# Bias rows by broadcast transfers instead of TensorE products, a two-quarter order of the near values, and a second norm split over VectorE and GpSimd

## The chip, the cores and the metric

The kernel runs on all 8 cores of one Trainium2 chip, each with its own 256 of the 2048 tokens; the cores never exchange data. The metric is device time in microseconds of the slowest core: 48.75 us as the median of three runs before the change. Below, P is a moment at which GpSimd begins the far products and E one at which ScalarE begins the exponential of the far scores; both are defined again where they are used.

## The reference, cut to what matters

One transformer block: a plain layer norm of x, then attention and a mixture of experts side by side on the normed x, summed with x.

```python
xn = _layernorm(x)                      # (1, 2048, 128)
x  = x + _block(xn, ...) + _L0_ffn_ref(xn, ...)

# _block: xn1 = _ln(xn)*g+b; q, k, v = split(xn1 @ qkv_w + qkv_b); 16 heads of 8
# 38 offsets: 0..32 and 48, 64, 96, 128, 192
scores = stack([einsum('bhnd,bhnd->bhn', q, shift(k, delta)) for delta in OFFSETS]) * scale + pos_bias
alpha  = softmax(where(n < delta, -inf, scores))
out    = sum(alpha[..., i, None] * shift(v, delta))
x      = x + (flat * sigmoid(xn1 @ gate_w + gate_b)) @ out_w + out_b
return x + gelu(_ln(x)*g2+b2 @ fc1_w + fc1_b) @ fc2_w + fc2_b

# _L0_ffn_ref: 8 experts, top 2 by softmax of the router logits
gu  = einsum('th,ehf->tef', flat, gate_up_proj) + gate_up_bias
act = (clip(up) + 1) * min(gate, 7) * sigmoid(1.702 * min(gate, 7))
out = sum over experts of w * (act @ down_proj + down_bias)
```

## The kernel before

Each core holds two tiles of 128 own tokens and two tiles of halo (the 256 tokens ahead of them). Every engine's program is one straight list written out by hand; engines meet only in semaphores, and each engine takes its list in order, so the order of the lines is the schedule. Nothing is planned at run time.

**Front.** Norm, transposes, then the products for queries and keys. `keys_values(p)` (L786) puts keys and values of two 128-token tiles into one PSUM bank, with tokens on partitions. The bias of the keys comes by a TensorE product ahead of them: `add_row` (L746) multiplies 40 rows of ones with `bias_row`. Its row 0 is the bias in a shortened float, row 32 the remainder. For that GpSimd fetches the raw row by its own queue and clears `bias_row` (L240 to L242), ScalarE copies it (L382), and GpSimd subtracts (L261), which sets `bias_done`; TensorE waits for it (L895) ahead of the first `keys_values`. ScalarE empties the banks into `kvf` (`far_evac`, L395), in between other work. When both are out, SyncE issues six transfers within SBUF (L212, L214) which lay shifted copies of keys and values for the far offsets into `kvf`.

**Near attention (offsets 0 to 32).** Blocks of 32 queries against windows of 64 keys. Four banks are filled ahead by ScalarE with the band of position biases (`band_out`, L357); in the first block of the bank 0 VectorE adds a starting mask (L557, `start_done`). `scores(b)` adds products on top; VectorE takes maxima (L563), shifts (L568) and, after ScalarE's exponential (L419), transposes 32x32 (L574). `near_values(b)` (L879) multiplies with values into `O_NEAR`; each product writes one quarter of 32 partitions, and the loop stays on one quarter for eight products before it goes on to the next.

**Far attention (5 offsets).** `q_out` (L441) empties the queries, bias included, with the scale applied. GpSimd multiplies queries and shifted keys (`far_scores`, L301; L305), once for each tile; VectorE sums over the 8 channels of a head (L633). GpSimd also makes masked copies of the near maxima (L331), which `maxima_to_tokens` (L869) moves to tokens. VectorE joins both maxima (L644), ScalarE takes the exponential `expo` (L462), and the far values follow on VectorE (tile 1) and GpSimd (tile 0, L309).

**Experts.** `experts_in(e)` makes gate and up products; ScalarE evaluates both (L424, L430); VectorE (or GpSimd for experts 0 and 1) clips up (L579, L338), VectorE multiplies the two (`times_gate`, L589), GpSimd multiplies with the router weight (`times_weight`, L323), `experts_out(e)` (L858) sums all experts in one bank.

**End.** After the attention's output product: x1 (L707), statistics (L711, L714), ScalarE's square root (L471), the inverse (L719), `z2` for both tiles on VectorE (L723), two transposes (L943), scale and shift by VectorE for tile 0 (L727) and by ScalarE for tile 1 (L475), the first feed-forward product (L951), gelu (L479), experts 6 and 7 of `experts_out`, the second product (L960), the last sum (L739) and the store.

## Time and profile before

| | |
|---|---|
| three runs, us | 48.53, 48.75, 48.88 (median 48.75) |
| profiled execution, us | 48.99 |
| its spans, core 0 to 7, us | 47.1, 45.3, 44.8, 46.2, 44.9, 46.2, 46.3, 45.9 |
| around the slowest span, us | 1.89 (48.99 less 47.1) |
| busy on core 0, us | TensorE 39.8, VectorE 32.0, ScalarE 28.9, GpSimd 26.1 |
| mean granted TensorE clock | 0.964 on core 0, 0.961 on core 6, 0.996 or more elsewhere |

A span runs from the first to the last instruction of a core. The reported time is that of the slowest core, so what a change does to a core of 44.8 us is not seen until the slower ones have gone below it. Clock 1.00 is 2.4 GHz, 0.50 is 1.2 GHz.

### The profile page before, as it was taken

Reading aid. Unit: us, or ns where it says so; the run is one execution under the profiler, and the core shown is the slowest. Engines: PE = TensorE matmul, PEld = TensorE weight load, DVE = VectorE, ACT = ScalarE, POOL = GpSimd, SP = SyncE. Lnnn points to the kernel's source line nnn. Section 1 sums busy time; section 2 is a strip of 40 time slices with the busy share of each in tenths; the row PEclk is TensorE's granted clock in tenths of the full one; section 3 lists DMA queues with packets and bytes.
Section 4 is the critical chain, followed back from the end, with each engine's and each line's share of the span. In section 5 each row is a group of like instructions: output and inputs, shape, how many; then the busy total and the mean of one; then the engine's idle time right before and its main releaser. Section 6 shows DMA issues by size and latency. Waiting matters only on the chain.

```text
span 47.1 us, 1045 instructions; the slowest of 8 cores (44.8 to 47.1 us)
## 1 busy us (share of the span) xinstructions
PE 39.8 (85%) x363; PEld 28.4 (60%) x363; DVE 32.0 (68%) x91; ACT 28.9 (61%) x62; POOL 26.1 (55%) x47
## 2 busy tenths in 40 slices
PE   0999895729999999996899999999999837999900
PEld 0333144319788859692898798678792404889800
DVE  2005974994440499899899789999999999603220
ACT  0560409999907945939962569997798395392000
POOL 1990009289738980309998839980969755340000
PEclk9999999999755899999999999999999999999999
DMA  0399499979995098910000299500000000000011
GB/s 0 50 301 115 121 260 189 153 184 414 406 377 195 12 210 245 270 46 14 0 7 7 70 275 327 230 10 0 0 0 0 7 0 0 0 0 14 0 56 56
DMA packets 3654, 5.44 MB, mean 115 GB/s; under 512 B 560, under 2 KB 2752, under 8 KB 3648
## 3 DMA queue, kind: packets, MB, share of 16 engines
q1 hardware_dynamic: 3184, 5.02, 39.6%
q10 hardware_dynamic: 432, 0.34, 2.5%
q8 instruction: 3, 0.05, 0.4%
q14 instruction: 3, 0.02, 0.2%
q0 software_dynamic: 32, 0.00, 0.0%
HBM read 4.31 MB, written 0.14 MB: 94 GB/s over the span
## 4 chain that ended last, share of the span: by engine, by line
PE 58%; DMA 12%; DVE 9%; ACT 7%; issue 4%; POOL 2%; SPq 1%; ACTq 0%
PE ps L847 14%; DMA wa<-in_w_first 12%; PE ps L813 9%; PE ps L888 8%; PE ps L792 7%; PE ps L951 4%; PE ps L960 4%; ACT vbd L438 3%; DVE th L589 3%; PE ps L860 3%; DVE z L723 2%; PE ps L747 2%; PE ps L830 2%; POOL bias_row L261 2%; PE ps L803 1%
## 5 line engine op out<-in xcount | busy, mean ns | idle before, releaser
L323 POOL TENSOR_TENSOR act_w<-th,w_rep 128x256 f32<-128x256 f32 x8 | 6.2, 786 | 3.7 <-DVE th L589 3.7
L847 PE MATMUL ps<-xn_t,gu 128*128 128x256 f32 x32 | 8.1, 392 | 0.0
L847 PEld LDWEIGHTS ps<-xn_t,gu 128*128 128x128 f32 x32 | 5.7, 189 | 1.0 <-ACT up L430 0.3
L752 PE MATMUL ps<-warm 128*128 128x512 bf16 x12 | 5.0, 587 | 1.2 <-DVE warm L497 1.2
L430 ACT ACTIVATE up<-ps,up_bias 128x256 f32<-128x256 f32 x8 | 3.8, 479 | 2.1 <-PE ps L847 2.1
L860 PE MATMUL ps<-act_w,down_sb 128*128 128x256 f32 x16 | 4.7, 399 | 0.3 <-POOL act_w L323 0.2
L813 PE MATMUL ps<-kbd,qm 128*128 128x256 f32 x16 | 4.6, 436 | 0.0
L563 DVE TENSOR_REDUCE nmax<-ps 128x8 f32<-128x512 f32 x4 | 2.7, 682 | 2.7 <-PE ps L813 2.6
L888 PE MATMUL ps<-vbd,prob_t 128*32 128x36 f32 x128 | 3.9, 199 | 0.5 <-ACT vbd L438 0.5
L589 DVE SCALAR_TENSOR_TENSOR th<-th,up 128x256 f32<-128x256 f32 x8 | 4.1, 546 | 0.1
L888 PEld LDWEIGHTS ps<-vbd,prob_t 128*32 128x32 f32 x128 | 3.7, 112 | 0.8 <-ACT vbd L438 0.8
L813 PEld LDWEIGHTS ps<-kbd,qm 128*128 128x128 f32 x16 | 3.7, 236 | 0.7
L305 POOL TENSOR_TENSOR prod<-q_tok,kvf 128x640 f32<-128x640 f32 x2 | 3.1, 1546 | 1.2 <-DMA kvf<-kvf 1.2
L860 PEld LDWEIGHTS ps<-act_w,down_sb 128*128 128x128 f32 x16 | 2.7, 189 | 1.7 <-POOL act_w L323 1.5
L424 ACT ACTIVATE th<-ps,wa 128x256 f32<-128x256 f32 x8 | 3.6, 477 | 0.0
L752 PEld LDWEIGHTS ps<-warm 128*128 128x128 bf16 x12 | 1.5, 134 | 3.5 <-issue 1.7
L792 PE MATMUL ps<-wa,h_t 128*128 128x256 f32 x8 | 3.2, 540 | 0.0
L419 ACT ACTIVATE prob<-prob 128x512 f32<-128x512 f32 x4 | 2.4, 626 | 1.2 <-DVE prob L568 1.1
L574 DVE STREAM_TRANSPOSE prob_t<-prob 128x512 f32<-128x512 f32 x4 | 2.8, 702 | 0.2 <-ACT prob L419 0.2
L568 DVE TENSOR_TENSOR prob<-ps,nmax 128x512 f32<-128x512 f32 x4 | 2.7, 677 | 0.0
L509 DVE BATCH_NORM_STATS2 stats<-xo 128x6 f32<-128x128 f32 x2 | 0.5, 284 | 2.9 <-DMA xo<-in_x_own 2.9
L338 POOL TENSOR_SCALAR up<-up 128x256 f32<-128x256 f32 x2 | 2.1, 1066 | 0.4 <-ACT up L430 0.4
(143 smaller groups left out, 84.5 us busy)
## 6 DMA issues: line engine op xcount, KB each, us to landing
gu<-in_gate_up SPq DMA_DIRECT2D x2, 512.0 KB, 8.9
w_rep<-w_rows SPq DMA_DIRECT2D x2, 512.0 KB, 5.1
kvf<-kvf SPq DMA_DIRECT2D x3, 192.0 KB, 3.0
down_sb<-in_down SPq DMA_DIRECT2D x1, 512.0 KB, 10.0
fc_sb<-in_fc SPq DMA_DIRECT2D x2, 256.0 KB, 7.2
wa<-in_w_first SPq DMA_DIRECT2D x1, 211.0 KB, 5.8
cl<-in_late_consts SPq DMA_DIRECT2D x1, 196.0 KB, 5.7
xo<-in_x_own SPq DMA_DIRECT2D x1, 192.0 KB, 3.3
```

The costliest lines, as they stand in the source:

```text
L305: P.tensor_tensor(heads_prod[:, t], q_tok[:, t, :].rearrange("p (h d) -> p h d", d=HD).unsqueeze(1).to_broadcast([128, NFAR, HEADS, HD]), ...
L323: P.tensor_tensor(act_w[:, e, :], th[:, e, :], w_rep[:, e, :], ALU.mult).then_inc(S["act_done"], 1)
L424: A.activation(th[:, e, :], bank(B_GU[e % len(B_GU)], 0, OWN), ACT.Gelu_apprx_sigmoid, bias=col(C_GU + 2 * e)).then_inc(S["th_done"], 1)
L430: A.activation(up[:, e, :], bank(B_GU[e % len(B_GU)], OWN, 2 * OWN), ACT.Identity, bias=up_bias[:, e:e + 1]).then_inc(S["u_done"], 1)
L574: V.transpose(prob_t[:, SC_BLOCKS * b:SC_BLOCKS * b + SC_BLOCKS].rearrange("p s g w -> p (s g w)"), prob[:, b, :]).then_inc(S["probt_done" ...
L589: V.scalar_tensor_tensor(out=th[:, e, :], in0=th[:, e, :], scalar=TOP, in1=up[:, e, :], op0=ALU.min, op1=ALU.mult).then_inc(S["gu_act"], 1)
L752: last = E.matmul(bank(b), warm[:, 0:128], warm[:], start=True, stop=True, skip_group_check=True)
L792: last = E.matmul(bank(B_FAR[p], 2 * D * i, 2 * D * i + 2 * D), h_t[:, 128 * k:128 * k + 128], wa[:, D:3 * D], start=False, stop=True, ski ...
L813: last = E.matmul(sc[b][:, i].rearrange("p g w -> p (g w)"), qm[:, s].rearrange("p j r -> p (j r)"), kbd[:, :, BLOCK * s:BLOCK * s + WINDO ...
L847: last = E.matmul(bank(B_GU[e % len(B_GU)], OWN * half, OWN * half + OWN), gu[:, e, INNER * half:INNER * half + INNER], xn_t[:], start=Tru ...
L860: return E.matmul(bank(B_ACC, 0, OWN), down_sb[:, e, :], act_w[:, e, :], start=False, stop=(e == EXPERTS - 1), skip_group_check=True)
L888: last = E.matmul(O_NEAR[32 * g:32 * g + 32, t, VB * hg:VB * hg + VB], prob_t[:, s, hg, BLOCK * half:BLOCK * half + BLOCK], vbd[:, s + hal ...
```

## The change

1. **Bias of keys and queries.** `add_row`, `ones`, `bias_row`, its fetch, copy and subtraction and all waits on `bias_done` go. In their place two transfers on SyncE's queue lay the bias rows, broadcast over 128 partitions, into `kv_row[:, 0:128]` (behind `wa`, ahead of `wr`) and `q_row` (behind `cl`). GpSimd clears the value half of `kv_row`. `far_evac` moves from ScalarE to VectorE, which adds `kv_row` as it empties the bank; it stands behind the last masked queries and ahead of the router logits. The queries' bias is added by GpSimd: scale the row, then add it to `q_tok` (two more GpSimd instructions ahead of the far products).
2. **Order on TensorE at the front.** `keys_values(0)`, `keys_values(1)`, then the logits (before: the logits between the two).
3. **First band.** The start mask is now in the transferred constants: `ca` holds two blocks of 256 columns (512 in place of 288), `band_out(0)` copies them as they are, and L557 goes.
4. **Near values.** The loop over blocks is innermost, so that consecutive products go to two different quarters in turn. `maxima_to_tokens` comes after `near_values(3)`, no longer ahead of `near_values(2)`.
5. **Far products.** GpSimd makes the masked maxima between `far_scores(0)` and `far_scores(1)`.
6. **End.** On VectorE: clip 5, gate 5, inverse, `z2` of tile 0, clip 6, gate 6 (before: clip 5, clip 6, inverse, gate 5, both tiles of `z2`, gate 6). `z2` of tile 1 is made by GpSimd, behind the weights of experts 0 to 4 and ahead of those of 5 to 7. `experts_out(5)` moves from behind the two transposes to behind the first feed-forward product.

```diff
@@ sync
                 sp.dma_start(wa[:], w_first).then_inc(S["wa_in"], 16)
+                sp.dma_start(kv_row[:, 0:D], key_row.to_broadcast([128, D])).then_inc(S["krow_in"], 16)
                 sp.dma_start(wr[:], router).then_inc(S["wr_in"], 16)
                 sp.dma_start(wg[:], w_gate).then_inc(S["wg_in"], 16)
                 sp.dma_start(cl[:], late_consts).then_inc(S["cl_in"], 16)
+                sp.dma_start(q_row[:], query_row.to_broadcast([128, D])).then_inc(S["qrow_in"], 16)
@@ gpsimd
-                pool.dma_start(row_raw[:], row).then_inc(S["row_in"], 16)
-                P.memset(bias_row[:].bitcast(fp32), 0.0).then_inc(S["bias_zero"], 1)
-                P.memset(ones[:].bitcast(fp32), 1.0)
+                P.memset(kv_row[:, D:], 0.0).then_inc(S["row_zero"], 1)
...
-                pool.wait_ge(S["row_hi"], 1)
-                pool.wait_ge(S["bias_zero"], 1)
-                P.tensor_tensor(bias_row[32:33, :], row_raw[:], bias_row[0:1, :].bitcast(fp32), ALU.subtract
-                                ).then_inc(S["bias_done"], 1)
...
-                for t in range(OWN_TILES):
-                    far_scores(t)
+                pool.wait_ge(S["qrow_in"], 16)
+                link(P.tensor_scalar(q_row_s[:], q_row[:], SCALE, None, ALU.mult))
+                pool.wait_ge(S["q_copied"], 1)
+                P.tensor_tensor(q_tok[:], q_tok[:], q_row_s[:].unsqueeze(1).to_broadcast([128, OWN_TILES, D]), ALU.add
+                                ).then_inc(S["qtok_done"], 1)
+                far_scores(0)
...
                                 ).then_inc(S["nmask_done"], 1)
+                far_scores(1)
...
-                for e in range(EXPERTS):
+                for e in range(5):
+                    times_weight(e)
+                pool.wait_ge(S["stats2"], 1)
+                pool.wait_ge(S["rs2_done"], 1)
+                P.tensor_scalar(z2[:, 1, :], x1[:, 1, :], mv[:, 1, 0:1], rs[:, 0, 1:2], ALU.subtract, ALU.mult
+                                ).then_inc(S["z2_pool"], 1)
+                for e in range(5, EXPERTS):
                     times_weight(e)
@@ scalar
-                A.copy(bias_row[0:1, :], row_raw[:]).then_inc(S["row_hi"], 1)
...
-                def far_evac(p):
-                    act.wait_ge(S["far_ps"], p + 1)
-                    A.copy(kvf[:, 8 * p:8 * p + 5:4].rearrange("p s k n -> p s (k n)"),
-                           bank(B_FAR[p]).rearrange("p (s n) -> p s n", s=2)).then_inc(S["far_ev"], 1)
@@ vector
-                dve.wait_ge(S["band_done"], 1)
-                V.tensor_tensor(sc[0][:, 0, :, 0:BLOCK], sc[0][:, 0, :, 0:BLOCK],
-                                ca[:, A_START:A_START + BLOCK].unsqueeze(1).to_broadcast([128, HG, BLOCK]), ALU.add
-                                ).then_inc(S["start_done"], 1)
+                def far_evac(p):
+                    dve.wait_ge(S["far_ps"], p + 1)
+                    V.tensor_tensor(kvf[:, 8 * p:8 * p + 5:4].rearrange("p s k n -> p s (k n)"),
+                                    bank(B_FAR[p]).rearrange("p (s n) -> p s n", s=2),
+                                    kv_row[:].unsqueeze(1).to_broadcast([128, 2, 2 * D]), ALU.add).then_inc(S["far_ev"], 1)
+                dve.wait_ge(S["krow_in"], 16)
+                dve.wait_ge(S["row_zero"], 1)
+                far_evac(0)
+                far_evac(1)
...
                 clip(5)
-                clip(6)
+                times_gate(5)
                 dve.wait_ge(S["sd2_done"], 1)
                 V.reciprocal(rs[:, 0, 0:OWN_TILES], sd[:, 0, 0:OWN_TILES]).then_inc(S["rs2_done"], 1)
-                times_gate(5)
                 dve.wait_ge(S["rs2_done"], 1)
-                for t in range(OWN_TILES):
-                    V.tensor_scalar(z2[:, t, :], x1[:, t, :], mv[:, t, 0:1], rs[:, 0, t:t + 1], ALU.subtract, ALU.mult
-                                    ).then_inc(S["z2_done"], 1)
+                V.tensor_scalar(z2[:, 0, :], x1[:, 0, :], mv[:, 0, 0:1], rs[:, 0, 0:1], ALU.subtract, ALU.mult
+                                ).then_inc(S["z2_done"], 1)
+                clip(6)
                 times_gate(6)
@@ tensor
-                    for s in range(SC_BLOCKS * b, SC_BLOCKS * b + SC_BLOCKS):
-                        g, t = s % 4, s // 4
-                        for hg in range(HG):
-                            for half in range(2):
+                    for hg in range(HG):
+                        for half in range(2):
+                            for s in range(SC_BLOCKS * b, SC_BLOCKS * b + SC_BLOCKS):
+                                g, t = s % 4, s // 4
...
-                pe.wait_ge(S["bias_done"], 1)
                 keys_values(0)
+                keys_values(1)
                 logits()
-                keys_values(1)
...
-                maxima_to_tokens()
                 near_values(2)
                 near_values(3)
+                maxima_to_tokens()
...
-                pe.wait_ge(S["z2_done"], OWN_TILES)
-                for t in range(OWN_TILES):
+                for t, name in enumerate(("z2_done", "z2_pool")):
+                    pe.wait_ge(S[name], 1)
                     E.transpose(bank(B_Z2[t], 0, 128), z2[:, t, :], ident).then_inc(S["z2_tr"], 1)
-                experts_out(5)
...
-                for e in range(6, EXPERTS):
+                for e in range(5, EXPERTS):
                     last = experts_out(e)
```

## Rows read from the trace of the kernel before

**Rows 1.** The cores: span and mean granted TensorE clock.

```profile
core 0: 47.1 us, clock 0.964
```

**Rows 2.** Timeline of core 0: start, duration, instruction, idle time before it and its releaser.

```profile
18.47 0.62 SPq L214 DMA_DIRECT2D kvf<-kvf  x1
...
21.17 3.06 POOL L305 TENSOR_TENSOR prod<-q_tok,kvf 128x640 f32<-128x640 f32 x2 [1.22 <-DMA kvf<-kvf]
...
26.32 0.32 PE L875 MATMUL ps<-nmax_m,cl 128*32 128x16 f32 x16
...
27.46 0.36 ACT L462 ACTIVATE expo<-expo 128x192 f32<-128x192 f32 x1 [0.56 <-DVE expo L647]
```

**Rows 3.** Timeline of core 3, 20.9 to 27 us.

```profile
20.91 3.05 POOL L305 TENSOR_TENSOR prod<-q_tok,kvf 128x640 f32<-128x640 f32 x2 [3.31 <-DMA kvf<-kvf]
...
23.92 0.41 POOL L331 TENSOR_TENSOR nmax_m<-nmax,wa 128x128 f32<-128x128 f32 x1
...
24.49 0.90 DVE L633 TENSOR_REDUCE sfar<-prod 128x80 f32<-128x720 f32 x1 [0.41 <-issue]
...
26.57 0.36 ACT L462 ACTIVATE expo<-expo 128x192 f32<-128x192 f32 x1 [2.04 <-DVE expo L647]
```

**Rows 4.** Timeline of core 2, where GpSimd begins the far products.

```profile
19.47 3.07 POOL L305 TENSOR_TENSOR prod<-q_tok,kvf 128x640 f32<-128x640 f32 x2 [2.02 <-DMA kvf<-kvf]
```

**Rows 5.** Core 0 by stretches: length, busy by engine, granted clock, DMA share, GB/s.

```profile
14.00:15.00 1.00, 1.00 (x3) 0.76 (x3) 0.00 (x0) 0.58 (x2) 0.84 (x3) 0.50 0.71 265
```

**Rows 6.** Timeline of core 3, the front and the shift transfers.

```profile
9.60 0.38 PE L747 MATMUL ps<-bias_row,ones 40*128 40x256 f32 x1 [0.86 <-POOL bias_row L261]
...
9.74 0.73 DVE L543 TENSOR_SCALAR qm<-ps,wa,q_scale 128x128 f32<-128x128 f32 x2
...
13.41 0.73 SPq L212 DMA_DIRECT2D kvf<-kvf  x1
...
16.82 0.62 SPq L214 DMA_DIRECT2D kvf<-kvf  x1
```

**Rows 7.** Core 3 by stretches, for the last two columns: DMA share, GB/s.

```profile
10.00:14.00 4.00, 4.00 (x20) 3.49 (x21) 2.19 (x10) 3.48 (x10) 2.86 (x9) 1.00 1.00 383
...
18.00:20.00 2.00, 1.64 (x45) 1.10 (x34) 2.00 (x4) 1.47 (x4) 0.00 (x0) 1.00 0.59 129
```

**Rows 8.** The page's DMA queue of SyncE: packets, MB, share of 16 engines.

```profile
q1 hardware_dynamic: 3184, 5.02, 39.6%
```

**Rows 9.** Timeline of core 0: products into quarters, and GpSimd's normed tiles.

```profile
7.69 0.88 POOL L255 TENSOR_SCALAR xn<-xo,rs,xn_shift 128x128 f32<-128x128 f32 x2
...
19.89 0.83 PE L830 MATMUL ps<-wa,h_t 128*32 128x32 f32 x72
...
20.36 0.65 DVE L568 TENSOR_TENSOR prob<-ps,nmax 128x512 f32<-128x512 f32 x1
...
22.50 1.96 PE L888 MATMUL ps<-vbd,prob_t 128*32 128x36 f32 x64 [0.51 <-ACT vbd L438]
```

**Rows 10.** Timeline of core 0, the second norm.

```profile
33.98 2.15 DVE L589 SCALAR_TENSOR_TENSOR th<-th,up 128x256 f32<-128x256 f32 x3
...
38.07 1.00 DVE L723 TENSOR_SCALAR z<-x,mv,rs 128x128 f32<-128x128 f32 x2
38.23 0.76 POOL L323 TENSOR_TENSOR act_w<-th,w_rep 128x256 f32<-128x256 f32 x1 [0.83 <-DVE th L589]
...
38.99 0.41 DVE L589 SCALAR_TENSOR_TENSOR th<-th,up 128x256 f32<-128x256 f32 x1
...
39.49 0.41 DVE L727 TENSOR_SCALAR h_t<-ps,wa 128x128 f32<-128x128 f32 x1
```

**Rows 11.** The chain that ended last, core 0, its end: start, duration.

```profile
40.16 1.97 PE ps L951 x8
42.13 0.86 PE ps L860 x4
42.99 1.80 PE ps L960 x16
```

61 lines of the change are left out of this document (24 added, 37 removed).

## The prediction

> **What bounds the kernel now.** I read the cores first. The time is that of the slowest, and the spans lie between 44.8 and 47.1 us; core 0 at 47.1 us has a granted clock of 0.964 [rows 1], core 3 comes to 46.2 us at full clock (table above). Then I took the timeline of several cores and looked for the point from which they all run alike. It is the exponential of the far scores (E): it starts at 27.46 us on core 0 [rows 2], at 26.57 on core 3 [rows 3]. Span less E is 19.64 and 19.63 us, and on the six other cores it lies between 19.5 and 19.8. So everything behind E is one fixed tail of 19.6 us, and what tells the cores apart is how early they come to E.
>
> What E waits for is in the same rows. On core 3 GpSimd stands idle 3.31 us for the last shift transfer and begins the far products at P = 20.91; VectorE's second sum starts 3.58 us later, E 5.66 us after P [rows 3]. Core 0 has P = 21.17, but E is 6.29 us behind it: TensorE had come to the masked maxima only at 26.32 [rows 2]. It was late because its clock stood at 0.50 (1.2 GHz), in the stretch from 12.3 to 15.6 us [rows 5]. So there are two ways to be late: the **kvf way** (transfers, far products, sums) and the **TensorE way** (scores, near values, maxima), the second only where the clock had fallen. In the tail VectorE is busy nearly without a gap until the statistics; from the first feed-forward product on it is TensorE's, 1.97 + 0.86 + 1.80 us [rows 11].
>
> **The front.** TensorE waited for the bias row before its first `keys_values`, 0.86 us on core 3 [rows 6], and three bias products of some 0.3 us each go too. With both `keys_values` together and at once, the second is out at about 10.9 us on core 3. But the emptying now stands on VectorE behind the masked queries, which end at 9.74 + 0.73 = 10.47 [rows 6]. One such pass should cost what its 512-wide one costs, 0.65 us [rows 9]: 10.5 + 2 x 0.65 = 11.8. The first shift transfer is then issued at about 11.8 in place of 13.41, the last at 15.2 in place of 16.82 [rows 6]: **1.6 us earlier**. The price on VectorE is 1.3 us ahead of the logits; the start mask (0.3) and 0.7 us of waiting for scores go, so the near maxima begin some 0.3 us earlier, not 1.6. ScalarE loses a small copy and two passes of 0.6 us, and its head values come about 0.7 us earlier.
>
> **The transfers.** This is the disputed cost. Landing of the last transfer comes 20.91 - 16.82 = 4.1 us after its issue on core 3 [rows 3, 6], though 21.17 - 18.47 = 2.7 on core 0, which issues it when the loads are long in [rows 2]. The 16 engines are full from 10 to 14 us at 383 GB/s, and still at 0.59 from 18 to 20 [rows 7]. An earlier issue therefore gains only if there is room. The change also adds load ahead of these transfers: two broadcasts of 128 packets of 512 B, and 112 KB more for `ca`. Lower bound of a broadcast: 64 KB at 383 GB/s, 0.17 us. Upper bound: by packets, as 3184 took 39.6% of 47.1 us [rows 8], 5.9 ns each or 0.75 us. I take 0.35 (they are short packets, but the mean packet of that row carries three times as much), and 0.4 us for `ca` (0.3 at 383 GB/s). Together **1.1 us**, bounds 0.6 to 2.1. Room for it: about 0.4 us of gaps before 10 us, and the gaps of 14 to 20 us, of which an earlier start can fill some 1.0. So -1.0 + 1.1 - 0.4 = -0.3: **P = 20.6** on the worst core. Bounds: all of the 1.6 and the 2.7 us latency would give 17.9, but GpSimd must first make the gate, the scaled row (0.3) and the sum (0.7, the size of its 128x256 sums), and is ready at 18.6; at the other end 20.91 + 0.9 = 21.8. The two new GpSimd instructions cost nothing while P lies behind 18.6; without that cover they would cost 1.1. `wa` and the gate weights land later too: `wa` by up to 0.3 us, behind which the transposes wait on some cores, and I let that stand within the bounds.
>
> **From P to E.** GpSimd's masked maxima (0.41) now lie between the far products, which delays the second by 0.4 to 0.5. Before, they lay behind it; and the second sum started not at the product's end (P + 3.05) but at P + 3.58, after the maxima [rows 3]. If the sum had really waited for the product's true end, it starts 0.1 us later than now. If it waits for whatever GpSimd does next, that is now a clip of 1.06 us, and it starts 1.1 us later; a gain is possible only if the maxima were irrelevant and slow, which the order excludes. I take 0.1, since the first sum does start while the next product runs. So E = P + 5.66 + 0.1.
>
> **The near values.** 64 products within one quarter take 1.96 us, 30 ns each; the head values, over four quarters in turn, 72 in 0.83 us, 11.5 ns [rows 9]. Two quarters should give 15 to 20 ns, about 0.8 us less for each pair of calls, between 0 and 1.2. `maxima_to_tokens` moves behind two of these calls, and the fourth waits for a VectorE transpose behind the first sum (P + 3.2), so the maxima are at tokens by about P + 4.3, ahead of the need at P + 5.0. The TensorE way thus gets about 2 us shorter (1.2 at the front, 0.9 of bias products, 0.8 at the first pair, less what VectorE holds back), and core 0 with its fallen clock stops being the slowest. Between E and the statistics nothing is removed from VectorE: 0.
>
> **The end.** Before, both tiles of `z2` took 1.00 us on VectorE, beside a GpSimd product of 0.76 us, then gate 6 and the scale of tile 0 at 39.49 [rows 10]. Now one tile goes to GpSimd at 0.44 us (0.88 for two [rows 9]), parallel to VectorE's 0.29. But clip 6 (0.28) and gate 6 (0.41 alone, 0.72 beside GpSimd [rows 10]) still precede the scale of tile 0. I get 38.4 + 0.45 + 0.7 = 39.5, the same start as before, and tile 1 about 0.2 earlier: the first feed-forward product gains 0.1. Bounds -0.4 (no collisions) to +0.6. `experts_out(5)` ran in the shadow of the scale; behind the feed-forward product it costs 0.86 / 2 = **0.43 us** on TensorE, as the second product follows it at once [rows 11]. The weights of experts 5 to 7 queue behind GpSimd's new wait, but are needed only after 42 us; behind TensorE's new wait for tile 1 stands the whole rest of its list, which is why I count fc1 from the later of the two tiles. `experts_in(0)` now waits for the copied queries, not for the biased ones: nothing. Tail: 19.63 + 0.35 = **20.0**.
>
> One rule bears on this, and the sum does without it. In the rows a gate beside GpSimd's product takes 0.72 in place of 0.41 us, but three gates and three products overlap within 2.4 us. The Trainium skill (SBUF — State Buffer, "Who interferes with whom") has the shared port pair locked for a whole instruction, so that the other engine fully blocks. Three pairs in 2.4 us speak against a full block, the second `z2` tile, which ends with GpSimd's product, for it.
>
> **The sum.** 20.6 + 5.66 + 0.1 + 20.0 = 46.4 us of span on the worst core, + 1.89 around it = 48.2 us. Against the profiled 48.99 this is 0.7 less; the profiled execution lies 0.24 above the median of 48.75, against which it is 0.5 us or 1.1% less.
>
> **The rivals.**
> - *The transfers land early.* There is more room than I count: P = 19.2. Then VectorE's own near chain (third transpose out at about 21.1) sets E at 24.9 to 25.1: 25.0 + 20.0 + 1.9 = **47.0**. For it: core 2 begins the far products at 19.47 already [rows 4]. Against it: all cores would have to, and 1.1 us of load is added.
> - *The second sum waits for the clip.* 48.2 + 1.0 x 0.7 (some of it hidden) = **48.9**, no change.
> - *The added load lands them later (slower).* Place: SyncE's queue between `wa` and the expert weights. Every byte and packet added there delays the shift transfers once the gaps are full; it decides when the added time exceeds 1.4 us plus the gain. With 2.1 us, P = 21.6: 48.2 + 1.0 = **49.2**. For it: share 1.00 from 10 to 14 us [rows 7].
> - *The end gets longer.* VectorE's clip 6 and gate 6 both blocked: 38.3 + 0.44 + 0.28 + 0.76 + 0.41 puts the scale at 40.2, fc1 0.6 later: 48.8. If besides TensorE, now idler between 26 and 28 us and before fc1, drops to 1.2 GHz there, 4.6 us of its chain stretch by up to 2: **49.5**.
> - *The change doesn't do what it says* (quarters in turn no faster): the TensorE way keeps 1 us of its gain, which is enough; no other time.
>
> **How the numbers follow.** A measurement of this kernel tells about 1% from no change. Chances: forecast 0.38 (47.8 to 48.6, half of it beyond 1% faster), early landing 0.19, clip 0.15, added load 0.13, end 0.15. Faster by over 1%: 0.19 + 0.19 + 0.04 = 0.42. Within 1%: 0.18 + 0.11 + 0.03 = 0.32. Slower: 0.02 + 0.11 + 0.13 = 0.26. For 8 in 10 the range runs from the early landing to the added load: 47.0 to 49.3.
>
> **What would show it.** First shift transfer at about 11.8 us; P between 20 and 21 on the worst core, and landing 3.5 to 5 us behind the last issue; span less E at 20.0; second sum at P + 3.7; 64 near products in about 1.1 us; fc1 at the same distance from the statistics, fc2 0.4 later. I am wrong if P moves by more than 1 us, if the sum waits for the clip, or if the clock falls in the tail.

## The result, and the profile after

The changed kernel takes 55.44 us (54.93 to 57.32, 4 runs) beside 48.81 us (48.53 to 49.11, 4 runs) for the kernel before: ratio 1.128, 95% interval 1.119 to 1.137. It is 6.6 us slower, where 48.2 us was forecast and 47.0 to 49.3 given as the range. The profiled execution took 55.12 us. Where an experiment below stands without a ratio, the lower clock on part of the chip left too few comparable runs, and I use medians and single cores.

First the cores, as in [rows 1].

```profile
core 0: 53.3 us, clock 0.904
...
core 2: 51.1 us, clock 0.933
...
core 6: 49.8 us, clock 0.966
```

Every core is longer, the best one (core 6, 49.8) by 2.7 us against the worst of before, 47.1. Next the same two marks as in the prediction, P (GpSimd begins the far products) and E (the exponential of the far scores). Timeline of core 0, answering to [rows 2, 3]:

```profile
17.00 0.63 SPq L216 DMA_DIRECT2D kvf<-kvf  x1
...
20.12 1.14 PE L878 MATMUL ps<-vbd,prob_t 128*32 128x36 f32 x64 [0.51 <-ACT vbd L433]
...
25.80 1.53 POOL L297 TENSOR_TENSOR prod<-q_tok,kvf 128x640 f32<-128x640 f32 x1 [1.33 <-DMA kvf<-kvf]
...
29.31 0.90 DVE L633 TENSOR_REDUCE sfar<-prod 128x80 f32<-128x720 f32 x1 [0.34 <-POOL prod L297]
...
31.39 0.36 ACT L457 ACTIVATE expo<-expo 128x192 f32<-128x192 f32 x1 [7.69 <-DVE expo L647]
```

P went from 21.17 to 25.80 (+4.6), E from 27.46 to 31.39 (+3.9), and the span less E from 19.64 to 53.3 - 31.39 = 21.9 (+2.3). On this core 3.9 + 2.3 = 6.2 us is the whole difference of the spans. So there are two losses, one ahead of P and one in the tail.

**Ahead of P.** The last shift transfer was issued at 17.00, earlier than core 0's 18.47 before, and yet landed 8.65 us after its issue, where it had taken 2.5 (the prediction's 2.7 runs on to P; by that measure it is 8.8 now). Who arrives how late is in the list of DMA issues (KB each, median us from issue to landing), after:

```profile
q1 hardware_dynamic: 3472, 5.15, 40.8%
...
gu<-in_gate_up SPq DMA_DIRECT2D x2, 512.0 KB, 13.0
...
kvf<-kvf SPq DMA_DIRECT2D x3, 192.0 KB, 7.0
...
cl<-in_late_consts SPq DMA_DIRECT2D x1, 196.0 KB, 10.0
...
kv_row<-in_key_row SPq DMA_DIRECT2D x1, 64.0 KB, 8.7
```

and before:

```profile
gu<-in_gate_up SPq DMA_DIRECT2D x2, 512.0 KB, 8.9
...
kvf<-kvf SPq DMA_DIRECT2D x3, 192.0 KB, 3.0
...
cl<-in_late_consts SPq DMA_DIRECT2D x1, 196.0 KB, 5.7
```

These take some 4 us longer from issue to landing: 4.3 for `cl`, 4.1 for `gu`, 4.0 for the shift transfers. The queue's share of engine time hardly grew (40.8%, against 39.6% in [rows 8]); as time it grew by 3.1 us, from 18.7 (39.6% of 47.1 us) to 21.7 (40.8% of 53.3 us). The stretches (length, busy by engine, granted clock, DMA share, GB/s) show what the engines did meanwhile. After, core 0:

```profile
6.00:7.00 1.00, 1.00 (x6) 0.47 (x5) 0.88 (x6) 0.00 (x0) 0.00 (x0) 1.00 0.80 75
7.00:8.00 1.00, 0.37 (x3) 0.21 (x3) 0.54 (x1) 0.80 (x2) 0.66 (x3) 1.00 0.82 17
8.00:9.00 1.00, 1.00 (x7) 0.81 (x8) 0.54 (x2) 1.00 (x1) 0.91 (x3) 1.00 0.90 58
```

Before, core 0:

```profile
7.00:8.00 1.00, 0.49 (x3) 0.33 (x4) 0.54 (x1) 0.98 (x2) 0.83 (x3) 1.00 1.06 186
```

The last two columns must be read together: at a share of 0.80 to 0.90 the engines moved 17 to 75 GB/s; in the same microsecond of before, from 7 to 8, it was 186 in place of 17. On this core they were occupied and carried next to nothing. On core 1 of the same execution the low stretch comes from 8 to 10 us, 20 and 16 GB/s, and there the share is 0.06 and 0.08: what the two have in common is the low rate, not the share. This is where the bias rows come in. There is a second effect on the issuing side. SyncE after, core 0:

```profile
6.32 2.83 SPq L201 DMA_DIRECT2D down_sb<-in_down  x1
...
12.64 0.71 SPq L206 DMA_DIRECT2D fc_sb<-in_fc  x1
13.40 0.74 SPq L214 DMA_DIRECT2D kvf<-kvf  x1
```

and before:

```profile
4.01 1.92 SPq L199 DMA_DIRECT2D down_sb<-in_down  x1
...
8.74 0.74 SPq L204 DMA_DIRECT2D fc_sb<-in_fc  x1
```

SyncE was still issuing loads until 13.35, though VectorE had emptied both banks by 12.25 (10.97 + 1.28, below). So the first shift transfer left at 13.4 and not at the 11.8 of the prediction. The two passes of VectorE, core 0, forecast at 2 x 0.65 from [rows 9]:

```profile
10.97 1.28 DVE L552 TENSOR_TENSOR kvf<-ps,kv_row 128x512 f32<-128x512 f32 x2
```

**In the tail.** Core 0 from the second norm to the feed-forward products, answering to [rows 10]:

```profile
42.18 0.35 DVE L721 TENSOR_SCALAR z<-x,mv,rs 128x128 f32<-128x128 f32 x1
42.33 1.00 POOL L343 TENSOR_SCALAR z<-x,mv,rs 128x128 f32<-128x128 f32 x1 [0.94 <-DVE rs L719]
42.44 0.29 DVE L579 TENSOR_SCALAR up<-up 128x256 f32<-128x256 f32 x1
...
43.17 0.41 DVE L726 TENSOR_SCALAR h_t<-ps,wa 128x128 f32<-128x128 f32 x1
...
43.38 0.33 PE L932 MATMUL ps<-xo,z 128*128 128x128 f32 x1 [0.47 <-POOL z L343]
...
43.74 0.46 ACT L470 ACTIVATE h_t<-ps,wa 128x128 f32<-128x128 f32 x1 [0.74 <-PE ps L932]
```

and the end of its chain of waits, answering to [rows 11]:

```profile
44.30 3.00 PE ps L939 x8
47.31 1.94 PE ps L850 x6
49.25 1.80 PE ps L948 x16
```

GpSimd's tile took 1.00 us, not 0.44. From the statistics to the first feed-forward product it is now 3.29 us (3.14 before). The eight products then took 3.00 in place of 1.97, and the expert products 1.94 for three experts in place of 0.86 for two. At full clock three would be 0.86 x 1.5 = 1.29. The granted clock was 0.50 from 46 to 48 us. On cores 2 and 6, where it stayed up in the feed-forward products, the tail is 20.25 and 20.20; on the six others 21.7 to 22.0. Before, it did not fall in the feed-forward products on any core. It had also been at 0.50 once before in the changed kernel, from 28 to 34 us on core 0, and around E on the two good cores too. Their tails show that this earlier fall cost the tail next to nothing.

### The profile page after: what moved, and what is told of

Its sections match the earlier page's. It is cut to its first block, busy times and chain, and to the rows that moved or that the text cites. A ratio compares the mean times of both kernels' runs of the same rounds, so it can differ in the third digit from the quotient of the medians.

```text
span 53.3 us, 1036 instructions; the slowest of 8 cores (49.8 to 53.3 us)
## 1 busy us (share of the span) xinstructions
PE 40.0 (75%) x360; PEld 28.2 (53%) x360; DVE 32.8 (62%) x91; ACT 27.6 (52%) x59; POOL 26.5 (50%) x47
## 3 DMA queue, kind: packets, MB, share of 16 engines
q1 hardware_dynamic: 3472, 5.15, 40.8%
## 4 chain that ended last, share of the span: by engine, by line
PE 31%; SPq 29%; DMA 16%; DVE 9%; POOL 5%; issue 3%; ACT 1%; DVEq 0%; POOLq 0%
DMA kvf<-kvf 16%; PE ps L837 12%; PE ps L939 6%; SPq L201 5%; SPq L214 4%; PE ps L850 4%; SPq L200 3%; PE ps L948 3%; DVE th L589 3%; POOL prod L297 3%; SPq L216 3%; SPq L202 2%; PE ps L878 2%; POOL z L343 2%; PE ps L846 2%
## 5 line engine op out<-in xcount | busy, mean ns | idle before, releaser
L837 PE MATMUL ps<-xn_t,gu 128*128 128x256 f32 x32 | 9.9, 458 | 0.0
L837 PEld LDWEIGHTS ps<-xn_t,gu 128*128 128x128 f32 x32 | 6.8, 225 | 1.6 <-ACT up L425 0.5
L878 PE MATMUL ps<-vbd,prob_t 128*32 128x36 f32 x128 | 3.2, 214 | 5.5 <-DVE prob_t L574 4.1
L878 PEld LDWEIGHTS ps<-vbd,prob_t 128*32 128x32 f32 x128 | 2.8, 124 | 6.3 <-DVE prob_t L574 4.2
L633 DVE TENSOR_REDUCE sfar<-prod 128x80 f32<-128x720 f32 x2 | 1.8, 903 | 6.0 <-POOL prod L297 6.0
L803 PE MATMUL ps<-kbd,qm 128*128 128x256 f32 x16 | 3.9, 389 | 1.1 <-ACT ps L369 1.1
L850 PEld LDWEIGHTS ps<-act_w,down_sb 128*128 128x128 f32 x16 | 3.4, 230 | 1.9 <-POOL act_w L315 1.3
L803 PEld LDWEIGHTS ps<-kbd,qm 128*128 128x128 f32 x16 | 2.9, 190 | 1.6 <-ACT qm L398 1.3
L939 PE MATMUL ps<-h_t,fc_sb 128*128 128x256 f32 x8 | 3.0, 541 | 0.6 <-ACT h_t L470 0.6
L285 POOL TENSOR_TENSOR base<-xt_sb,xn_t 128x256 f32<-128x256 f32 x1 | 0.7, 731 | 4.3 <-DMA xt_sb<-in_xt 4.3
```

What stands on the lines that cost most here:

```text
L803: last = E.matmul(sc[b][:, i].rearrange("p g w -> p (g w)"), qm[:, s].rearrange("p j r -> p (j r)"), kbd[:, :, BLOCK * s:BLOCK * s + WINDO ...
L837: last = E.matmul(bank(B_GU[e % len(B_GU)], OWN * half, OWN * half + OWN), gu[:, e, INNER * half:INNER * half + INNER], xn_t[:], start=Tru ...
L850: return E.matmul(bank(B_ACC, 0, OWN), down_sb[:, e, :], act_w[:, e, :], start=False, stop=(e == EXPERTS - 1), skip_group_check=True)
L878: last = E.matmul(O_NEAR[32 * g:32 * g + 32, t, VB * hg:VB * hg + VB], prob_t[:, s, hg, BLOCK * half:BLOCK * half + BLOCK], vbd[:, s + hal ...
L939: E.matmul(bank(B_FC1[f], 0, OWN), fc1_sb[:, 128 * f:128 * f + 128], h2_t[:], start=True, stop=True).then_inc(S["fc1_ps"], 1)
```

## The experiments

All on eight cores. A median stands beside that of the kernel before on the same chip at the time: 48.33 us for `rows_apart`, `before_broadcasts`, `before_rows_apart` and `rows_in_late`; 48.86 for `late_old_end`, `late_loads_behind`, `before_new_end` and `before_near_order`; 48.31 for `late_behind_old_end`, `before_loads_behind`, `before_copies_8` and `before_expert5_late`; 48.25 for `before_norm_split`, `late_shift_held` and `late_behind_norm_split`.

**1. The bias rows.** Three runs with the two broadcasts put apart. `rows_apart` is the changed kernel with 128 copies of each row in HBM, so that each partition fetches its own:

```diff
-                sp.dma_start(kv_row[:, 0:D], key_row.to_broadcast([128, D])).then_inc(S["krow_in"], 16)
+                sp.dma_start(kv_row[:, 0:D], key_row).then_inc(S["krow_in"], 16)
...
-        "key_row": qkv_b[None, D:2 * D], "query_row": qkv_b[None, 0:D],
+        "key_row": rows(qkv_b[D:2 * D]), "query_row": rows(qkv_b[0:D]),
```

> The changed kernel, but both bias rows lie 128 times in HBM and each partition fetches its own copy: same bytes, same number of 512 B packets, same place in the queue. Theory (one address): what is slow is that 128 packets fetch the same 512 B of HBM. Then the far products begin at 19.5 to 21.5 us on the slowest core (25.8 with the broadcasts), and the time is 47.5 to 49.5 us. Rival (load): the packets and bytes as such are too many; then nothing changes, 54.5 to 56 us.

Measured: 53.02 us (50.85 to 53.44), no ratio. P 20.4 to 22.9 on the eight cores, 23.7 to 25.8 in the changed kernel. So P moved by about 3 us as the theory says, but the time met neither account. P is still up to 1.4 us later than expected, and the new end is still in: the tail is 20.2 on three cores, 21.6 to 22.0 on four and 23.1 on the slowest.

`before_broadcasts` is the kernel before, with the two broadcasts added at the same places of SyncE's queue; nothing reads them:

```diff
                 sp.dma_start(wa[:], w_first).then_inc(S["wa_in"], 16)
+                sp.dma_start(kv_row[:], key_row.to_broadcast([128, D])).then_inc(S["krow_in"], 16)
...
                 sp.dma_start(cl[:], late_consts).then_inc(S["cl_in"], 16)
+                sp.dma_start(q_row[:], query_row.to_broadcast([128, D])).then_inc(S["qrow_in"], 16)
```

> The kernel before, with nothing changed but the two broadcast transfers added at the places in SyncE's queue where the change has them; their tiles are read by nothing. Theory (one address) and the rival (load) both expect the far products 3 to 5 us later than before and 52 to 54.5 us. A third account, that the earlier emptying makes the shift transfers collide with the loads and the broadcasts matter little, expects 48.5 to 49.5 us.

Measured: 53.74 us (52.88 to 55.76), no ratio, 5.4 us above the kernel before, and 4.6 us above it in its fastest run. On cores 3 and 4 the last shift transfer is issued when it was before (16.9 and 17.0, against 16.8 and 16.7), and P still comes 4.1 and 3.9 us later. Core 0 by stretches (the last two columns are DMA share and GB/s), and the landing of shift transfers:

```profile
7.00:8.00 1.00, 0.43 (x4) 0.46 (x5) 0.49 (x1) 0.98 (x2) 0.90 (x4) 1.00 0.06 19
```

```profile
kvf<-kvf SPq DMA_DIRECT2D x3, 192.0 KB, 7.5
```

`before_rows_apart` adds the same bytes at the same places from 128 copies in HBM:

```diff
+                sp.dma_start(kv_row[:], key_row).then_inc(S["krow_in"], 16)
...
+                sp.dma_start(q_row[:], query_row).then_inc(S["qrow_in"], 16)
```

> The kernel before with the same two additional transfers, but from 128 copies in HBM, again read by nothing. Theory (one address): up to 0.6 us more than before, 48.8 to 49.5 us. Rival (load): as with the broadcasts, 52 to 54.5 us.

Measured: 49.22 us, ratio 1.018 (1.009 to 1.026). The same stretch and landing:

```profile
7.00:8.00 1.00, 0.66 (x5) 0.69 (x6) 0.63 (x2) 0.98 (x2) 0.95 (x3) 1.00 0.70 126
```

```profile
kvf<-kvf SPq DMA_DIRECT2D x3, 192.0 KB, 3.8
```

In the first of the two the engines moved 19 GB/s, here at a share of 0.06, so slow packets need not show as a high share. Same number and size of packets (3942 in both), same bytes, same places: 5.4 us against 0.9. SyncE is held up too. It had issued its last load by 15.45 us on core 0 of the first and by 9.68 on core 0 of the second, with the same list of transfers (11.0 to 15.5 and 9.2 to 10.7 over the eight cores):

```profile
14.80 0.65 SPq L208 DMA_DIRECT2D fc_sb<-in_fc  x1
```

```profile
8.97 0.71 SPq L208 DMA_DIRECT2D fc_sb<-in_fc  x1
```

So it is neither the packets nor the bytes. What differs is that all 128 packets of a broadcast fetch one row of 512 B. `before_copies_8` stands between the two, with 8 copies, each fetched 16 times:

```diff
+                sp.dma_start(kv_row[:], key_row.unsqueeze(1).to_broadcast([8, 16, D])).then_inc(S["krow_in"], 16)
+                sp.dma_start(q_row[:], query_row.unsqueeze(1).to_broadcast([8, 16, D])).then_inc(S["qrow_in"], 16)
...
+        "key_row": np.tile(qkv_b[None, D:2 * D], (8, 1)), "query_row": np.tile(qkv_b[None, 0:D], (8, 1)),
```

> The kernel before with both bias rows added to unread tiles from 8 copies in HBM, each fetched 16 times, in place of one copy fetched 128 times. Theory (packets on one address queue up): the cost falls with the number of fetches for each address, so little is left, 48.8 to 50.0 us. Rival (any broadcast source is slow, whatever its address): as with one copy, 52.5 to 54.5 us.

Measured: 49.91 us, ratio 1.033 (1.025 to 1.042), the shift transfers landing after 5.0 us. With 128, 16 and 1 fetches of an address the kernel loses 5.4, 1.6 and 0.9 us; the intervals of the last two just touch. The run with 8 copies is a broadcast in the program as well, so the form of the transfer is not what costs.

Nor is every broadcast of one row slow. The kernel has had another all along: `w_rep` lays rows of 4 KB (the weights of four experts) over 128 partitions, twice. In the kernel before:

```profile
w_rep<-w_rows SPq DMA_DIRECT2D x2, 512.0 KB, 5.1
```

From 28 to 30 us, when these are under way on core 0, its engines move 330 GB/s at a share of 0.95. Two things are different there: each fetch is 4 KB and not 512 B, and each core reads rows that it wrote itself, while the bias rows are inputs common to all eight, which fetch them at the same time. No run separates the two, so what is shown is the cost of these short rows and not of broadcasts at large.

**2. No separate transfers for the rows.** `rows_in_late` is the changed kernel with both rows as further columns of the late constants, which are replicated in HBM already, so that two transfers fall away:

```diff
+C_QR = C_OBR + D
+C_KR = C_QR + D
+N_L = C_KR + D
...
-                sp.dma_start(kv_row[:, 0:D], key_row.to_broadcast([128, D])).then_inc(S["krow_in"], 16)
-                sp.dma_start(cl[:], late_consts).then_inc(S["cl_in"], 16)
-                sp.dma_start(q_row[:], query_row.to_broadcast([128, D])).then_inc(S["qrow_in"], 16)
+                sp.dma_start(cl[:, 0:N_L], late_consts).then_inc(S["cl_in"], 16)
```

> The changed kernel, but both bias rows ride at the end of the late constants (128 packets longer by 1 KB, no packet more, two transfers fewer to issue). Theory (one address): at least as fast as with rows apart, 47.3 to 49.3 us, the far products at 19.3 to 21 us. Rival (load): the bytes remain and the packets go, so the time lies between, 50 to 53 us.

Measured: 51.77 us, ratio 1.070 (1.063 to 1.076). That gives back 3.7 of the 6.6 us. The time lies in the range of the rival, whose point is that the bytes remain, and not in the theory's: the broadcasts were not all of the loss. P 21.0 to 22.8, tail 20.2 on four cores and 21.6 to 21.9 on the four whose clock fell.

`late_old_end` also puts back the whole end (part 6 of the change):

```diff
-                for t, name in enumerate(("z2_done", "z2_pool")):
-                    pe.wait_ge(S[name], 1)
+                pe.wait_ge(S["z2_done"], OWN_TILES)
+                for t in range(OWN_TILES):
                     E.transpose(bank(B_Z2[t], 0, 128), z2[:, t, :], ident).then_inc(S["z2_tr"], 1)
+                experts_out(5)
```

> Rows in the late constants, and the end put back as it was (both tiles of the second norm on VectorE, clip 6 and gate 5 in the old order, experts_out(5) behind the transposes). Theory (the new end starves TensorE): the tail from the exponential of the far scores to the end is 19.6 to 19.8 us on every core and the clock stays at 2.4 GHz in the feed-forward products; with the exponential at 27 to 28.4 us on the slowest core the time is 49.0 to 50.0 us. Rival (the clock falls because TensorE stood idle long before, waiting for the shift transfers): some cores still show 1.2 GHz there, and 51 to 52 us.

Measured: 50.78 us, ratio 1.034 (1.024 to 1.044). Tail 19.6 to 19.8 on all eight cores, with no fall of the clock in the feed-forward products, as expected. The time is above the 49.0 to 50.0 expected, as E comes as late as 29.0 us: the front is still slower than before. P is 21.1 to 23.4, though the last shift transfer is issued at 14.9 to 16.1 (16.7 to 18.5 before):

```profile
kvf<-kvf SPq DMA_DIRECT2D x3, 192.0 KB, 5.9
```

**3. What lies ahead of the shift transfers.** In `late_behind_old_end` the five loads that are needed last go behind the six shift transfers; the rest is `late_old_end`:

```diff
-                sp.dma_start(down_sb[:], down).then_inc(S["down_in"], 16)
-                sp.dma_start(db[:], down_bias).then_inc(S["db_in"], 16)
                 sp.dma_start(xt_sb[:], xt).then_inc(S["xt_in"], 16)
-                sp.dma_start(outw[:], out_w).then_inc(S["outw_in"], 16)
-                sp.dma_start(fc1_sb[:], fc1).then_inc(S["fc1_in"], 16)
-                sp.dma_start(fc2_sb[:], fc2).then_inc(S["fc2_in"], 16)
...
+                sp.dma_start(down_sb[:], down).then_inc(S["down_in"], 16)
+                sp.dma_start(db[:], down_bias).then_inc(S["db_in"], 16)
+                sp.dma_start(outw[:], out_w).then_inc(S["outw_in"], 16)
+                sp.dma_start(fc1_sb[:], fc1).then_inc(S["fc1_in"], 16)
+                sp.dma_start(fc2_sb[:], fc2).then_inc(S["fc2_in"], 16)
```

> Rows in the late constants, the last five loads behind the shift transfers, and the old end. Theory: both effects add, far products at 18.7 to 19.4 us, exponential of the far scores at 24.3 to 25.4 us, tail 19.7 us with the clock at 2.4 GHz in the feed-forward products on every core; 46.2 to 47.2 us, faster than both kernels. Rival (the front gained so much that the clock now falls elsewhere): 47.8 us or more.

Measured: **46.58 us, ratio 0.963 (0.957 to 0.970)**, faster than both kernels. Its slowest core:

```profile
core 5: 44.4 us, clock 1.000
```

Its shift transfers land after 3.1 us, and P is 18.5 to 19.2. Timeline of that core:

```profile
15.58 0.62 SPq L211 DMA_DIRECT2D kvf<-kvf  x1
...
17.72 0.55 POOL L320 TENSOR_SCALAR q_row_s<-cl 128x128 f32<-128x128 f32 x1
18.36 0.72 POOL L322 TENSOR_TENSOR q_tok<-q_tok,q_row_s 128x256 f32<-128x256 f32 x1
19.16 1.55 POOL L297 TENSOR_TENSOR prod<-q_tok,kvf 128x640 f32<-128x640 f32 x1
```

No idle time is shown before the far products: GpSimd's own list, with the two new instructions, is now what they wait for.

`late_loads_behind` is the same queue order with the new end. Against `late_behind_old_end`, on TensorE (the orders of VectorE and GpSimd are those of the change too):

```diff
-                pe.wait_ge(S["z2_done"], OWN_TILES)
-                for t in range(OWN_TILES):
+                for t, name in enumerate(("z2_done", "z2_pool")):
+                    pe.wait_ge(S[name], 1)
                     E.transpose(bank(B_Z2[t], 0, 128), z2[:, t, :], ident).then_inc(S["z2_tr"], 1)
-                experts_out(5)
```

> Rows in the late constants, the new end kept, and the five loads that are needed last (down, its bias, out_w, fc1, fc2; 1.1 MB) issued behind the six shift transfers. Theory (the shift transfers now start in the thick of the loads and share the engines with them): the far products begin at 18.5 to 20 us on the slowest core in place of 22.8, and the time is 47.0 to 49.5 us, depending on the clock at the end. Rival (their own packets take that long): the far products begin at 21 us or later, 50.5 to 52 us.

Measured: 48.84 us, ratio 0.997 (0.990 to 1.003). P 18.7 to 19.4 as above; the new end alone takes the gain back (tail 20.2 to 20.7 on five cores, 21.8 to 22.2 on three). The 20.7 is core 2's, where GpSimd waits 1.81 us for `w_rep`, which now stands behind the five loads as well.

`before_loads_behind` makes the same move of all five loads (`outw`, `fc1_sb` and `fc2_sb` too) in the kernel before:

```diff
-                sp.dma_start(down_sb[:], down).then_inc(S["down_in"], 16)
-                sp.dma_start(db[:], down_bias).then_inc(S["db_in"], 16)
...
+                sp.dma_start(down_sb[:], down).then_inc(S["down_in"], 16)
+                sp.dma_start(db[:], down_bias).then_inc(S["db_in"], 16)
```

> The kernel before with only the last five loads issued behind the shift transfers. Theory (the shift transfers wait behind loads): their last lands 2.7 us behind its issue, far products at 19.3 to 19.6 us where the clock stays, 47.2 to 48.2 us. Rival (the shift transfers are bound by their issue and their own packets, as they start late enough): 48.4 to 49.0 us.

Measured: 48.22 us (46.97 to 48.52), no ratio. Its profiled execution was the fastest, 46.97 us: spans 44.7 to 45.2, P 19.3 to 19.9. In its three other runs the longest core (46.3 to 46.7) is one with a mean clock of 0.96, while in four of the six runs of `late_behind_old_end` no core is below 0.996. How much of `late_behind_old_end`'s gain is the queue's and how much the change's front is therefore not settled by the medians. By P, between these two profiles, the front is worth 0.7 to 0.8 us.

`late_shift_held` asks whether issuing early does harm. SyncE also waits for the second bank of scores, which puts the last issue at 16.1 to 16.9:

```diff
                 sp.wait_ge(S["far_ev"], 2)
+                sp.wait_ge(S["sc_ps"], 2)
```

> Rows in the late constants, old end, and SyncE issues the shift transfers only when the second bank of scores is done, about 13.3 us in place of 11.5 to 12.3. Theory (bytes ahead of them decide, an early start neither helps nor harms while the queue is full): the far products begin as without the hold, 21 to 23.5 us, 50.0 to 51.3 us. Rival (an early start harms, as the small packets within SBUF slow the loads down): the far products begin 0.7 us or more earlier, 48.8 to 49.8 us.

Measured: 49.76 us, ratio 1.026 (1.019 to 1.033). P 20.8 to 22.6, as a mean over the cores 0.5 us earlier than in `late_old_end` (21.1 to 23.4), though the last transfer was issued 1.1 us later. The theory (no effect) and the rival (0.7 us or more) both miss that. The two ran in different groups and their intervals overlap, so this is a hint that early issue harms a little, no more.

**4. The near values.** `before_near_order` has only part 4 of the change, the later `maxima_to_tokens` included:

```diff
-                    for s in range(SC_BLOCKS * b, SC_BLOCKS * b + SC_BLOCKS):
-                        g, t = s % 4, s // 4
-                        for hg in range(HG):
-                            for half in range(2):
+                    for hg in range(HG):
+                        for half in range(2):
+                            for s in range(SC_BLOCKS * b, SC_BLOCKS * b + SC_BLOCKS):
+                                g, t = s % 4, s // 4
```

> The kernel before with the new loop order of the near values and the maxima moved behind them. 64 products take 1.1 us in place of 1.96. Theory: the near values stand beside the way of the far transfers on all cores whose clock stays, so the time is 48.0 to 48.6 us, no change, or up to 0.5 us less where a core with a fallen clock was the slowest. Rival (TensorE bounds the middle): 0.8 to 1.6 us less, 46.8 to 47.5 us.

Measured: 48.82 us, ratio 1.002 (0.995 to 1.009): the quicker products buy nothing by themselves, and cost nothing.

**5. The end.** `before_new_end` has only part 6 of the change, with VectorE's and TensorE's order as there; GpSimd's part of it:

```diff
-                for e in range(EXPERTS):
+                for e in range(5):
+                    times_weight(e)
+                pool.wait_ge(S["stats2"], 1)
+                pool.wait_ge(S["rs2_done"], 1)
+                P.tensor_scalar(z2[:, 1, :], x1[:, 1, :], mv[:, 1, 0:1], rs[:, 0, 1:2], ALU.subtract, ALU.mult
+                                ).then_inc(S["z2_pool"], 1)
+                for e in range(5, EXPERTS):
                     times_weight(e)
```

> The kernel before with the new end alone. Theory (the new end starves TensorE): tail 20.2 us where the clock stays, 21.6 to 22 us on the cores where it falls to 1.2 GHz in the first feed-forward product; time 49.3 to 50.8 us. Rival (idleness before counts): the clock stays on all cores, tail 20.2 us, 48.8 to 49.2 us.

Measured: 51.18 us, ratio 1.046 (1.038 to 1.054). Core 5, whose clock stays, has a tail of 20.23:

```profile
39.04 1.97 PE L955 MATMUL ps<-h_t,fc_sb 128*128 128x256 f32 x8 [0.60 <-ACT h_t L481]
```

Core 4, whose clock falls, has 21.94:

```profile
39.72 2.86 PE L955 MATMUL ps<-h_t,fc_sb 128*128 128x256 f32 x8 [0.59 <-ACT h_t L481]
```

Its stretches around it (PE busy is the first figure after the length, the granted clock the third from the right):

```profile
38.72:39.72 1.00, 0.33 (x1) 0.17 (x2) 0.90 (x3) 0.46 (x1) 1.00 (x3) 1.00 0.00 0
40.00:42.00 2.00, 2.00 (x8) 1.61 (x7) 0.45 (x1) 1.18 (x3) 0.89 (x2) 0.66 0.00 0
42.00:44.00 2.00, 2.00 (x6) 1.61 (x5) 0.00 (x0) 0.71 (x2) 0.00 (x0) 0.50 0.04 8
```

The first of these is the microsecond ahead of the feed-forward products. The same one on core 5, whose clock stays:

```profile
38.04:39.04 1.00, 0.33 (x1) 0.17 (x2) 0.90 (x3) 0.46 (x1) 1.00 (x3) 1.00 0.00 0
```

It is the same to the last figure, and so on all eight cores: TensorE was busy for 0.33 us of the last one, 0.66 of the last two and 2.3 of the last four. Five of them lost the clock and three did not. On core 0 of the kernel before it was 0.84, 0.88 and 2.7.

The two halves of part 6, each alone on the kernel before. `before_expert5_late` only moves `experts_out(5)`:

```diff
-                experts_out(5)
...
-                for e in range(6, EXPERTS):
+                for e in range(5, EXPERTS):
```

> The kernel before with only experts_out(5) moved behind the first feed-forward product. Theory: tail 19.64 + 0.43 = 20.1 us where the clock stays, and this product is what kept TensorE active enough ahead of the feed-forward products, so on some cores the clock falls there and the tail is 21.7 us; 49.5 to 50.8 us. Rival (the later second tile of the norm does it): 20.1 us on all cores, 48.7 to 49.2 us.

Measured: 50.47 us, ratio 1.046 (1.036 to 1.056). Tail 20.05 on six cores, 21.5 on cores 3 and 5. First product of core 3:

```profile
39.48 3.46 PE L950 MATMUL ps<-h_t,fc_sb 128*128 128x256 f32 x8 [0.60 <-DVE h_t L727]
```

`before_norm_split` is `before_new_end` with `experts_out(5)` back behind the transposes:

```diff
                     E.transpose(bank(B_Z2[t], 0, 128), z2[:, t, :], ident).then_inc(S["z2_tr"], 1)
+                experts_out(5)
...
-                for e in range(5, EXPERTS):
+                for e in range(6, EXPERTS):
```

> The kernel before with the new end but experts_out(5) left behind the transposes. Theory (experts_out(5) is what keeps the clock up): no core falls to 1.2 GHz in the feed-forward products, tail 19.64 + 0.15 = 19.8 us, time 48.3 to 48.9 us, no change. Rival (the later second tile starves TensorE as well): some cores fall, tail 21.4 us, 49.5 to 50.5 us.

Measured: 50.19 us, ratio 1.037 (1.032 to 1.043). The theory, no fall where `experts_out(5)` stands behind the transposes, is refuted: the split of the norm isn't free either. Tail 20.05 on seven cores, 21.5 on core 7, where the clock fell. On core 0:

```profile
38.99 0.70 PE L865 MATMUL ps<-act_w,down_sb 128*128 128x256 f32 x2 [0.37 <-POOL act_w L323]
39.52 1.89 PE L956 MATMUL ps<-h_t,fc_sb 128*128 128x256 f32 x8
```

The late tile makes GpSimd's product for expert 5 late as well, so `experts_out(5)` starts only at 38.99 and pushes the feed-forward product to 3.61 us behind the statistics.

`late_behind_norm_split` is the fast kernel of group 3 with this half of the end. Against `late_loads_behind`:

```diff
                     E.transpose(bank(B_Z2[t], 0, 128), z2[:, t, :], ident).then_inc(S["z2_tr"], 1)
+                experts_out(5)
...
-                for e in range(5, EXPERTS):
+                for e in range(6, EXPERTS):
```

> As the fastest version so far (rows in the late constants, last five loads behind the shift transfers), with the second norm split over VectorE and GpSimd and experts_out(5) at its old place. Theory: tail 19.8 us on all cores, 46.4 to 47.0 us, no better than with both tiles on VectorE. Rival (clock falls): 48 us or more.

Measured: 48.71 us (47.86 to 49.75), no ratio. Tail 20.0 on six cores, 21.7 on two: the gain of 46.58 is gone again.

## Why the prediction was wrong, point by point

**What bounds the kernel: held.** The span less E is one nearly fixed tail for a given end and clock: 19.6 to 19.8 us in all profiles with the old end apart from `before_broadcasts` (19.8 to 20.7, with the clock fallen behind E). With the old end the cores differ by E.

**The transfers: the step that failed first.** The term was 1.1 us of added load, with 0.35 for each broadcast and 0.75 as its bound. The two together cost 5.4 us (4.6 in the fastest run) when put alone into the kernel before, and P, forecast at 20.6, came at 23.7 to 25.8. The bounds came from the mean rate of the queue and its mean packet. Neither row contains a packet that reads what all its neighbours read, and a mean of the queue cannot bound an unusual transfer. The cost appears in the GB/s of the stretches, 17 where there had been 186. The rival "the added load lands them later" (49.2) had the right place, SyncE's queue between `wa` and the expert weights, but not the cause: it counts bytes and packets, and the same bytes and packets from 128 copies cost 0.9 us.

**The shift transfers 1.6 us earlier: failed, and it would have brought nothing.** The first was issued at 13.40 on core 0 and 12.5 to 13.5 elsewhere, not 11.8, as SyncE was still issuing loads. Where it did come early (`late_old_end`, last at 14.9 to 16.1), the transfers landed 5.9 us after issue and P was later than before. The prediction's "an earlier issue gains only if there is room" was the right sentence; its 1.0 us of room was wrong: on these cores there was none. Only with the five late loads out of the way do they land after 3.1 us. The Trainium skill (DMA: Bandwidth & Descriptors, "Queues, rings and completion order") says that each DMA engine consumes the descriptors of one issuing engine's row in ring order. By that, the shift transfers wait for whatever stands before them in SyncE's queue. The runs agree: 5.9 us behind the loads, 3.1 without them. They would look the same if the moved loads merely left the engines free, so the order within the queue is not shown apart from that.

**GpSimd ready at 18.6: nearly right.** With the transfers out of the way, P lies at 18.5 to 19.2, where GpSimd's list ends, and the two new instructions (0.55 + 0.72) lie on the path, against 1.1 in the prediction for that case.

**From P to E: right.** The second sum started 3.51 us after P (3.7 forecast), directly behind the product; it does not wait for the clip, and that rival is out. P to E came to 5.59 us, against 5.66 and the 5.76 forecast.

**The near values: right.** 64 products took 1.14 us (1.1 forecast, 1.96 before), 17.8 ns each. By themselves they move nothing.

**The end: the second step that failed.** The forecast was a tail of 20.0. With the clock up it is 20.2: `experts_out(5)` costs the 0.43 forecast (0.4 in `before_expert5_late`), but the first feed-forward product comes 0.15 later rather than 0.1 earlier. The reason is GpSimd's tile: it was counted at 0.44 us "parallel to VectorE's 0.29" and takes 1.00. Its transpose, ScalarE's scale (0.46) and then the product follow in line. VectorE's tile is indeed 0.3 us earlier (scale at 2.16 us behind the statistics, 2.47 before), which is of no use. The prediction weighed a rule that bears on this and left it out of the sum, because "three pairs in 2.4 us" spoke against a full block. That rested on a misread row. The gate's 0.72 us in [rows 10] is a mean, 2.15 / 3. One by one the three gates of core 0 before began at 33.98, 34.85 and 35.19 and took 0.94, 0.41 and 0.94 us. The two long ones each began just behind a product of GpSimd (33.88 and 35.01), the short one between products. The second and the third:

```profile
34.85 0.41 DVE L589 SCALAR_TENSOR_TENSOR th<-th,up 128x256 f32<-128x256 f32 x1
...
35.19 0.94 DVE L589 SCALAR_TENSOR_TENSOR th<-th,up 128x256 f32<-128x256 f32 x1
```

The third lost 0.53 us against the second, of the 0.66 us for which GpSimd's product (0.84 us long) still ran. The Trainium skill (SBUF — State Buffer, "Who interferes with whom") has it that where VectorE's instruction runs in a two-port mode, whichever of the two engines issues first keeps the shared port pair for the whole instruction and the other fully blocks, and that a VectorE instruction with two SBUF inputs contends with a GpSimd one that reads SBUF. The gates agree with that, and the new tile in the main: GpSimd began it at 42.33, and a block until VectorE's clip 6 ended at 42.73, then the 0.44 of [rows 9], would make 0.84 us, an estimate from these rows; 1.00 was measured. The collision is the likely cause and not a shown one, as no run has this tile on GpSimd with VectorE idle beside it.

The larger part of the tail's loss is the clock. It was part of the rival "the end gets longer", with 49.5 us and 0.15, and the stretch of the chain was priced well (by up to 2 us; measured 1.5 to 1.8 between cores of one run). The rival's sum was not: 49.5 holds only 0.7 of those 2 us on top of its own 48.8. Its other cause, VectorE's clip 6 and gate 6 both blocked, did not come: they took 0.29 and 0.43 us. Its chance was too small. In `before_new_end` the five longest cores are the five whose clock fell. Each half of part 6 alone costs about 0.4 us of tail and also goes with a fallen clock on one or two cores, and a kernel is as slow as its slowest core. What TensorE did before it fell: it was busy 0.33 us of the last one before the feed-forward products, with no expert product between the transposes and them. But that holds for the three cores that kept the clock as well, and the clock fell in `before_norm_split` too, where there is an expert product between. That the new end goes with the fall is shown by the counts (0 of 8 cores with the old end, 5, 2 and 1 of 8 with the new one and its two halves) and by the ratios; how it brings the fall about is not.

**How it adds up.** In ratios to the kernel before, each step on its own comparison: the change 1.128; without the broadcasts 1.070; with the old end 1.034; with the late loads behind 0.963. That is about 5.8, 3.6 and 7.1 points. What stays open: why `late_old_end` is 1.9 us slower than the kernel before. The added bytes alone were worth 0.9 us in `before_rows_apart`, and early issue may be part of the rest, as `late_shift_held` hints. The 112 KB more for `ca`, VectorE's emptying of the banks, and parts 2, 3 and 5 of the change were never put alone. Also open is why TensorE's clock fell behind the second norm on some cores and not on others that had done the same work at the same distance.

## What to carry to other kernels

Do not price a broadcast of a short row from HBM by its bytes or packet count: lay the row out in HBM once per partition, or let it ride in constants that are replicated anyway. Read single instructions where a price rests on a mean: 0.94, 0.41 and 0.94 say something that 0.72 hides. Before moving a transfer earlier, read what stands ahead of it in its own queue; here sending the loads of the last stage behind it was what turned an earlier issue into an earlier landing. A small move of work on TensorE just ahead of a chain of products can come with a lower clock for the whole chain, on some cores only, so read that stretch's clock on every core.
